# Graph layer kernel: ScalarE's first chunk requests spread over the first column's work, and a fifth chunk buffer in the tail

### Which function is being tuned?

```python
# layer 0: gates, with adj used twice (mask and recency), so squared
messages = x @ W_msg + b_msg
q, k = messages @ W_q, messages @ W_k
probs = sigmoid(q @ k.T / sqrt(128) + gate_bias)
aggregated = (probs * adj * adj) @ messages
updated = relu(concat([x, aggregated], 1) @ W_upd + b_upd)
x1 = layernorm(x + layernorm(updated) * ln_gamma + ln_beta)
# layer 1: normalised hop
a_hat = adj + eye
d = rsqrt(sum(a_hat, -1))
h = (a_hat * d[:, None] * d[None, :]) @ x1
out = layernorm(x1 + relu(h @ W + b))
```

### What does the change do?

At the start ScalarE issues only its two requests of chunk 0 ahead of the weight copies; those of chunks 1, 2 and 3 come behind q_hi, k_hi and the first square. The gate bias is loaded by SyncE instead of ScalarE. In the tail a fifth chunk buffer is used, a view of the four tiles of gated squares, filled once all aggregations are done; the tail's chunks go round five buffers. The output tiles that lay there go: the scaled rows lie in degp and rows_sb, and the normalised rows are written in place over them, so that scaling a column waits until the store of the column two before it has landed.

```diff
@@ -32,6 +32,7 @@
 KEPT_BACK = 7
 SPLIT_V = (1, 3)
 NAT = 4
+EXTRA = 1
 
 MID = dict(cols=-20, beta=-16, evac0=-3, deg=0, evac1=1, deg_rd=1, upd=3, rows=3, rows_rd=4, relu=5, stat1=7, inv1=8,
            norm1a=12, norm1b=13, gamma=14, affine=16, stat2=18, inv2=18, norm2a=21, norm2b=22, ya=23, yb=24, x1=24,
@@ -85,9 +86,11 @@
         self.hops_of, self.tiles_of = [], []
         self.chunks = []
         self.kept = []
+        self.first_late = GATES
         for rg in range(NC):
             self.add_range(rg)
         self.tail = len(self.hops_of)
+        self.first_late = len(self.chunks)
         self.add_tail()
         self.visits.sort(key=lambda w: w.last_hop)
         for n, w in enumerate(self.visits):
@@ -108,7 +111,8 @@
 
     def add_chunk(self, block, col):
         n = len(self.chunks)
-        buf = n % NAT
+        past = n - self.first_late
+        buf = n % NAT if past < NAT else past if past < NAT + EXTRA else self.chunks[n - NAT - EXTRA].buf
         older = [m for m, ch in enumerate(self.chunks) if ch.buf == buf]
         if older:
             assert self.tiles[self.chunks[older[-1]].last].v == V - 1
@@ -199,7 +203,9 @@
         k_sb = [sb(f"k_sb{n}", [P, 2, CW], F32R) for n in range(2)]
         m_sb = [sb(f"m_sb{n}", [P, CW]) for n in range(2)]
         q_sb = sb("q_sb", [P, 2, CW], F32R)
-        sq = [sb(f"sq{n}", [P, CW]) for n in range(SQR)]
+        sq_all = sb("sq_all", [P, SQR, CW])
+        sq = [sq_all[:, n, :] for n in range(SQR)]
+        nat.append(sq_all[:, :, :].rearrange("p a (c w) -> p (a c) w", w=CW // A))
         adj_hi = [sb(f"adj_hi{n}", [P, CW], F32R) for n in range(SPLIT)]
         adj_lo = [sb(f"adj_lo{n}", [P, CW], F32R) for n in range(SPLIT)]
         sT = sb("sT", [P, N])
@@ -226,7 +232,8 @@
         vec_rows, ones_row = agg_col[0:1, 0:4 * D], agg_col[0:1, 4 * D:4 * D + P]
 
         y_rows = agg_col[:, :]
-        f_res, f_t, f_o = ([t[:, :] for t in three] for three in (m_sb, sq[0:2], sq[2:4]))
+        f_res, f_t = ([t[:, :] for t in two] for two in (m_sb, (degp, rows_sb)))
+        f_o = f_t
 
         acc = ctx.enter_context(nc.psum_tensor("acc", [P, CW], F32))
         hop_ps = ctx.enter_context(nc.psum_tensor("hop_ps", [P, CW], F32))
@@ -235,7 +242,7 @@
         const_in, made, vec_ps, vec_done, wt_ps, wt_rd, wg_ps, wg_rd = sems(
             "const_in", "made", "vec_ps", "vec_done", "wt_ps", "wt_rd", "wg_ps", "wg_rd")
         first_in, yl_kept, yl_in, sd_rd, rs_rd, o_late = sems("first_in", "yl_kept", "yl_in", "sd_rd", "rs_rd", "o_late")
-        nat_in = sems(*(f"nat_in{n}" for n in range(NAT)))
+        nat_in = sems(*(f"nat_in{n}" for n in range(NAT + EXTRA)))
         k_in, m_in, q_in = sems("k_in0", "k_in1"), sems("m_in0", "m_in1"), sems("q_in0", "q_in1")
         x_in, xT_kept, k_kept, m_kept = (sems(n + "0", n + "1") for n in ("x_in", "xT_kept", "k_kept", "m_kept"))
         q_kept, y_kept, x1_kept = sems("q_kept", "y_kept", "x1_kept")
@@ -344,6 +351,10 @@
                 src = by_slot(f_o[1][a * BLK:(a + 1) * BLK, :])[:, half * KT // 2:(half + 1) * KT // 2, :]
                 eng.dma_start(dst, src).then_inc(out_done[1], DMA)
 
+        def load_extra(eng, parts):
+            eng.wait_ge(agg_done, GATES)
+            load_chunk(eng, plan.first_late + NAT, parts)
+
         @block.sync
         def _(sp):
             def load_x(c):
@@ -401,6 +412,8 @@
 
             load_x(0)
             load_chunk(sp, 0, (0, 1))
+            sp.dma_start(gb_col[:, :], gate_bias.rearrange("(a b) -> a b", b=1).to_broadcast([P, 1])
+                         ).then_inc(const_in, DMA)
             for dst, src in ((w_1, W1), (w_ut, W_upd[0:D, :]), (w_ub, W_upd[D:2 * D, :])):
                 sp.dma_start(dst[:, :], src).then_inc(const_in, DMA)
             for n, src in enumerate((ln_gamma, ln_beta, b1, b_upd)):
@@ -411,6 +424,8 @@
                 load_chunk(sp, n, (0, 1))
             for step in range(STEPS):
                 rg, at = divmod(step, RANGE)
+                if step == GATES:
+                    load_extra(sp, (0, 1))
                 for t in plan.tiles_of[step]:
                     if t.v == V - 1 and (n := plan.chunks[t.chunk].then) >= 0:
                         sp.wait_ge(turned, t.n + 1)
@@ -698,8 +713,9 @@
 
             def scale_z(c):
                 act.wait_ge(z_ps, c + 1)
-                act.wait_ge(agg_done, GATES)
-                act.wait_ge(o_rd, max(0, c - 1))
+                act.wait_ge(deg_ps, NC)
+                act.wait_ge(x1_rd, 2 * NC)
+                act.wait_ge(out_done[c % 2], A * DMA * (c // 2))
                 for k in range(KT):
                     last = nc.scalar.activation(f_t[c % 2][:, tile_at(k)], lg[c % 2][:, tile_at(k)], ACT.Copy,
                                                 scale=dinv[:, c * KT + k:c * KT + k + 1])
@@ -707,7 +723,6 @@
 
             def norm3(c):
                 act.wait_ge(inv3, c + 1)
-                act.wait_ge(out_done[c % 2], A * DMA * (c // 2))
                 normalise(f_o[c % 2], f_t[c % 2]).then_inc(o_rd, 1)
 
             def last_root():
@@ -716,7 +731,6 @@
 
             def last_norm():
                 act.wait_ge(inv3, NC)
-                act.wait_ge(out_done[1], A * DMA * (NC // 2 - 1))
                 normalise(f_o[1], f_t[1], HALVES[0]).then_inc(o_rd, 1)
                 act.wait_ge(o_late, 1)
                 store_half(act, 1)
@@ -724,10 +738,7 @@
             for dst, src in ((w_q, W_q), (w_k, W_k), (w_msg, W_msg)):
                 act.dma_start(dst[:, :], src).then_inc(first_in, DMA)
             act.dma_start(bm_col[:, :], b_msg.rearrange("(d o) -> d o", o=1)).then_inc(first_in, DMA)
-            act.dma_start(gb_col[:, :], gate_bias.rearrange("(a b) -> a b", b=1).to_broadcast([P, 1])
-                          ).then_inc(first_in, DMA)
-            for n in range(NAT):
-                load_chunk(act, n, (2, 3))
+            load_chunk(act, 0, (2, 3))
             act.wait_ge(made, 5)
             act.wait_ge(wt_ps, 1)
             nc.scalar.activation(in_h[7][:, 3 * D:5 * D], lg[1][:, 0:2 * D], ACT.Copy).then_inc(wt_rd, 1)
@@ -735,8 +746,12 @@
             nc.scalar.activation(w_g, lg[1][:, 0:D], ACT.Copy).then_inc(wg_rd, 1)
             m_columns(0)
             q_hi(0)
+            load_chunk(act, 1, (2, 3))
             k_hi(0)
+            load_chunk(act, 2, (2, 3))
             square(0)
+            load_chunk(act, 3, (2, 3))
+            act.wait_ge(const_in, 8 * DMA)
             for t in plan.hops_of[0]:
                 if t.split >= 0:
                     high(t)
@@ -771,6 +786,7 @@
                 if (c := at_mid("evac1", step)) is not None:
                     evacuate(c, 1)
                     if c == NC - 1:
+                        load_extra(act, (2, 3))
                         nc.scalar.activation(warm[:, :], eps_col[:, :], ACT.Sqrt)
                 if (c := at_mid("relu", step)) is not None:
                     relu(c)
@@ -949,7 +965,7 @@
                 last.then_inc(z_ps, 1)
 
             pe.wait_ge(made, 5)
-            pe.wait_ge(first_in, 5 * DMA)
+            pe.wait_ge(first_in, 4 * DMA)
             nc.tensor.transpose(lg[1][:, 0:D], w_q, ident[:, :])
             nc.tensor.transpose(lg[1][:, D:2 * D], w_k, ident[:, :]).then_inc(wt_ps, 1)
             x_columns(0)
@@ -959,7 +975,7 @@
             pe.wait_ge(wg_rd, 1)
             k_columns(0)
             m_rows(0)
-            pe.wait_ge(const_in, 7 * DMA)
+            pe.wait_ge(const_in, 8 * DMA)
             nc.tensor.matmul(acc[:, 0:4 * D], ones_row, vec_rows, start=True, stop=True).then_inc(vec_ps, 1)
             logits(0)
             for step in range(STEPS):
@@ -1086,7 +1102,7 @@
 
             def last_rows():
                 t = f_t[1]
-                dve.wait_ge(o_rd, NC - 2)
+                dve.wait_ge(out_done[1], A * DMA * (NC // 2 - 1))
                 for half in range(2):
                     dve.wait_ge(z_ps, NC + half)
                     for k in HALVES[half]:
@@ -1106,7 +1122,6 @@
                 nc.vector.scalar_tensor_tensor(out=nmr[:, :], in0=mv[:, :, 0], scalar=-1.0, in1=rs[:, 0:KT],
                                                op0=ALU.mult, op1=ALU.mult).then_inc(inv3, 1)
                 dve.wait_ge(inv3, NC)
-                dve.wait_ge(out_done[1], A * DMA * (NC // 2 - 1))
                 for k in HALVES[1]:
                     last = nc.vector.tensor_scalar(f_o[1][:, tile_at(k)], t[:, tile_at(k)], rs[:, k:k + 1], nmr[:, k:k + 1],
                                                    ALU.mult, ALU.add)
```

### Where does the old version spend its time?

How to read it: one execution, slowest core, us unless ns; L and a number is a source line. 1 busy time by engine, 2 the same in 40 slices (tenths; PEclk the granted TensorE clock), 3 DMA queues, 4 the chain that set the end, 5 groups by cost and what they waited for, 6 DMA issues and landing times.

```text
span 2640.6 us, 26275 instructions
## 1 busy us (share of the span) xinstructions
PE 2542.8 (96%) x8362; PEld 1530.4 (58%) x8362; DVE 1728.7 (65%) x1903; ACT 1416.5 (54%) x1611; POOL 1961.6 (74%) x1649
## 2 busy tenths in 40 slices
PE   5999999999999999999999999999999999999997
PEld 3555655565566566655666566665656565666443
DVE  3776776577657766676657666575566565665776
ACT  3666675466556655575456644465444466444123
POOL 3777698669887888698877878778778688886132
PEclk9999999989999999999999999999999999999999
DMA  9999998979979998797789889897897987788997
GB/s 239 263 263 266 239 243 240 208 173 237 254 183 230 229 267 189 206 249 221 219 220 219 204 208 248 218 221 187 211 240 188 237 194 188 201 210 195 257 287 168
DMA packets 495025, 588.82 MB, mean 223 GB/s; under 512 B 18340, under 2 KB 453544, under 8 KB 494888
## 3 DMA queue, kind: packets, MB, share of 16 engines
q10 hardware_dynamic: 243040, 315.59, 46.6%
q1 hardware_dynamic: 251848, 271.55, 42.0%
HBM read 548.80 MB, written 38.27 MB: 222 GB/s over the span
## 4 chain that ended last, share of the span: by engine, by line
PE 58%; POOL 14%; issue 4%; DMA 1%; DVE 1%; SPq 1%; ACT 1%; DVEq 0%; POOLq 0%; ACTq 0%
PE acc L866 17%; PE hop_ps L896 16%; PE lg L847 13%; PE hop_ps L903 10%; POOL degp L469 6%; POOL degp L471 5%; DMA nat<-in_adj 1%; POOL adj_lo L475 1%; DVE stats L1048 0%; PE hop_ps L915 0%; PE hop_ps L926 0%; PE hop_ps L925 0%; DVEq L1049 0%; POOL rs L517 0%; POOL sd L515 0%
## 5 line engine op out<-in xcount | busy, mean ns | idle before, releaser
L1012 DVE TENSOR_TENSOR sq<-lg,sq 128x1024 f32<-128x1024 f32 x512 | 624.5, 1220 | 785.4 <-ACT lg L648 785.0
L847 PE MATMUL lg<-q_sb,k_sb 128*128 128x512 f32 x3072 | 993.1, 458 | 16.0 <-DVE sq L1012 15.2
L1005 DVE STREAM_TRANSPOSE adjT<-nat 128x1024 f32<-128x1024 f32 x800 | 960.0, 1223 | 40.0 <-DMA nat<-in_adj 35.8
L866 PE MATMUL acc<-sq,m_sb 128*128 128x512 f32 x2048 | 971.8, 597 | 0.0
L648 ACT ACTIVATE lg<-lg,small 128x1024 f32<-128x1024 f32 x512 | 555.2, 1084 | 694.3 <-PE lg L847 679.0
L847 PEld LDWEIGHTS lg<-q_sb,k_sb 128*128 128x128 f32 x3072 | 578.7, 189 | 359.6 <-issue 228.8
L469 POOL TENSOR_TENSOR degp<-degp,adjT 128x512 f32<-128x512 f32 x496 | 637.5, 1285 | 55.6 <-DVE adjT L1005 13.6
L475 POOL TENSOR_TENSOR adj_lo<-adjT,adj_hi 128x1024 fp32r<-128x1024 f32 x210 | 498.0, 2378 | 227.7 <-ACT adj_hi L655 227.4
L471 POOL TENSOR_TENSOR degp<-degp,adjT 128x512 f32<-128x512 f32 x496 | 636.6, 1283 | 38.9
L866 PEld LDWEIGHTS acc<-sq,m_sb 128*128 128x128 f32 x2048 | 388.8, 191 | 345.8 <-issue 311.0
L644 ACT ACTIVATE sq<-adjT 128x1024 f32<-128x1024 f32 x512 | 537.8, 1050 | 93.5 <-DVE adjT L1005 81.7
(11 more groups left out here) (101 smaller groups left out, 750.9 us busy)
## 6 DMA issues: line engine op xcount, KB each, us to landing
nat<-in_adj SPq DMA_DIRECT2D x400, 512.0 KB, 7.4
nat<-in_adj ACTq DMA_DIRECT2D x400, 512.0 KB, 10.0
k_sb<-k_split ACTq DMA_DIRECT2D x56, 1024.0 KB, 9.9
m_sb<-messages ACTq DMA_DIRECT2D x56, 512.0 KB, 11.4
y_s<-y_split SPq DMA_DIRECT2D x21, 512.0 KB, 11.9
k_split<-k_sb SPq DMA_DIRECT2D x8, 1024.0 KB, 8.5
q_split<-sT SPq DMA_DIRECT2D x14, 512.0 KB, 10.3
q_sb<-q_split ACTq DMA_DIRECT2D x14, 512.0 KB, 11.3
```

What stands on the lines that cost most here:

```text
L847: last = nc.tensor.matmul(lg[g % 2][:, bank(slot)], k_sb[j % 2][:, kp, tile_at(2 * t.v + slot)], q_sb[:, qp, bank(h)], start=(kp == 0 and ...
L866: last = nc.tensor.matmul(acc[:, bank(h)], m_sb[j % 2][:, tile_at(2 * t.v + slot)], sq[g % SQR][:, bank(slot)], start=(at in (0, V) and sl ...
L1005: nc.vector.transpose(adjT[t.n % RING][:, :].rearrange("p (k c s) -> p k c s", k=2, s=BLK), nat[ch.buf][:, :, 2 * t.v * BLK:(2 * t.v + 2) ...
L1012: nc.vector.tensor_tensor(sq[g % SQR][:, :], lg[g % 2][:, :], sq[g % SQR][:, :], ALU.mult).then_inc(gated, 1)
```

### What were the times without the change?

| what | before |
|---|---|
| time, median of three | 2638.58 us |
| profiled execution, its time / its span | 2642.46 / 2640.6 us |
| TensorE busy share of the span | 96% |
| VectorE, ScalarE, GpSimd | 65%, 54%, 74% |
| chain that ended last: TensorE / GpSimd / waiting for adj chunks | 58% / 14% / 1% |
| HBM traffic, mean | 222 GB/s |
| two chunk requests of ScalarE at 42.50 us, time to issue | 1.09 us |
| DMA, 2500 to 2540 us | share 1.10, 300 GB/s |
| output store in the tail, median from issue to landing | 11.7 us |
| VectorE's transposes from 2200 us on, waiting for chunks | 11.0 us in 3 waits |

### What was predicted before the run?

The prediction saw two places that matter: the first 40 us, and the tail, where TensorE and chunk loads are nearly even. 2638.6 - 8 (start) - 5 (tail) = 2625.6 us; it predicted 2626, 8 in 10 between 2619 and 2633.

### Did it help?

The kernel needs nearly the same time, 0.19% less.

The change took 2632.56 us at the median of 22 runs (2625.55 to 2636.03), beside 2636.96 us for the kernel before in as many runs (2629.14 to 2645.39). The ratio is 0.9981, with a 95% interval of 0.9973 to 0.9990: 5 us faster (4.4 by the two medians), where 13 were forecast. Run again beside other runs of before, the change gave 0.9984 (0.9973 to 0.9996).

The account below looks back on a forecast made before the run.

Parts of the forecast that it names:

- The start: First 40 us: weight copies behind two requests instead of eight, column products nearly 10 us earlier; 8 us counted as saved.
- the price of ScalarE's later requests: Start: six requests go between ScalarE's works; two cost 1.1 us where the queue has room, one or two pairs before first sigmoid.
- a full queue: Start, ScalarE's six later requests: nothing saved there; with store waits of 3 us in five columns, 2646 us; slower given 0.03.
- The tail: After the last gate: fifth buffer gives 7 us, most later chunk waits go, waits for output stores count against it; 5 us net.
- The shift of the start lives on: After the start: TensorE has hardly a gap from 60 to 210 us, so the 8 us saved should last.

### Why was the prediction wrong in its size?

The change was forecast at 13 us faster (8 at the start and 5 in the tail); it is 5 us faster (0.9981, interval 0.9973 to 0.9990), and 4 in the second comparison. The direction held, the size did not: by marks in the profiles both terms were too large, the start's far more. That the time, 2632.56 us, still lies within 2619 to 2633 is luck: the range was counted from 2638.6 us for the kernel before, which took 2636.96 in the 22 runs; 0.9981 of 2638.6 would be 2633.6. The chance of 0.86 was put on more than 0.2% faster, and the measured 0.19% is just short of that.

**The start: the step that failed is the price of ScalarE's later requests.** The forecast said that a pair costs 1.1 us where the queue has room, and that one or perhaps two pairs lie ahead of the first sigmoid. It named a full queue only as the way to a slower kernel. The first part held: with two requests ahead of them, the weight copies' table load moved from 22.56 to 11.34 us and the logits from 35.59 to 25.40. But all three pairs stood ahead of the first sigmoid and began within about 6 us (19.25, 23.07 and 25.27 us), and they took 0.86, 2.08 and 9.08 us to issue. The third is the main cause of the missing gain: with that pair given to SyncE and nothing else changed, the first sigmoid began at 27.46 us instead of 35.73 and 30.69 in two profiles of the change, and the kernel took 2623.8 us, 0.9950 of before (0.9936 to 0.9963), so 8 to 9 us less than the change. The 8 us of the forecast were there to be had; the change kept about 3. (This is read from the end of the first range, in few profiles: 286.13 and 283.11 us with the old start, 284.6 on average; 275.55 to 285.81 with the new one, where the four with three pairs on ScalarE average 281.9 and the one with the pair moved is the 275.55.)

That ScalarE is held by its own queue, which drains slowly, and not by the act of issuing, is inferred from the first profile of the change. At 19.25 us the two instructions took 0.86 us, and the only chunk requests that ScalarE had made before, chunk 0's, had landed (its first tile, which waits for all four, was turned at 16.53). At 25.27 us four requests had gone out within 6 us. The DMA engines were full from 25 to 40 us (shares of 1.04 to 1.10), but that alone does not hold an issuing engine: while ScalarE's third pair hung, SyncE issued three requests at 27.64, 28.02 and 28.68 us in 0.34 to 0.62 us each, and at 41.26 us, with the share at 1.16, ScalarE's next pair took 0.86 us. No run varied the number of requests under way by itself. The Trainium skill, DMA: Bandwidth & Descriptors, section "Issuing engines are not separate DMA queues", says that requests of all issuing engines end on the same 16 DMA engines, and that issuing from several only saves the sequencer's time for it, "which is usually small relative to the DMA itself". This place is an exception to the "usually": issuing two requests took 9.08 us of ScalarE, where its chunk requests of the first 45 us landed at a median of 13.6 us after their issue.

A second price was not in the sum: while ScalarE was held, TensorE idled from 30 to 35 us, and then its granted clock was 0.50 (1.2 GHz) for 10 us. With the pair moved, it was 0.66 in one window of 5 us and 1.00 around it, as in the kernel before (0.66 from 45 to 50 us).

**The tail: the buffer was sized about right, the stores were not.** The forecast gave 7 us to the fifth buffer, hoped for up to 10, and took off a part for scaling that now waits for a store. With the buffer and output tiles of their own, the stretch from the last update to the end is 186.8 us, against 195.7 and 193.7 in two profiles without a fifth buffer, so 8 us shorter; the kernel took 2625.06 us, 0.9957 of before, 6 to 7 us less than the change. VectorE's waits for chunks, 11.0 us, went to none. But with the rows written in place the stretch stands at 190.8 to 192.8 us in four profiles, so that costs 5 us, and 3 are left of the 5 forecast. The wait itself, 3.47 us in the first profile of the change, was within the 1 to 4 us foreseen; what was too small is what follows from it. In one output column the store landed 15 us after its last request, in a queue that also carries the chunks, and the wait ran through ScalarE, GpSimd and VectorE to a stop of TensorE of 4.15 us, after which two groups took 2.9 us more at a granted clock of 0.73 and 0.58 (3.78 and 3.06 instead of 1.98 and 1.95). With tiles of their own TensorE waited 0.49 us at that place.

**The shift of the start lives on: right, as far as seven profiles show.** In six of them the order of the ends of the first range (275.55 to 286.13 us) is the order of the last updates (2430.57 to 2444.89). The seventh is the first profile of the change: of the 14 us between it and the profile before, 8.8 arose between 286 and 798 us, where the change does nothing. That stretch took 512.1 us before, 503.3 in this profile, and 512.1 in the second of the change. TensorE stops near 450 and 650 us in all three (2.7 to 4.1 and 2.5 us), but in this one its granted clock stayed at 1.00 behind both, where it was down to 0.76 and 0.50 at 450 and to 0.50 and 0.82 at 650 in the other two. So the 8.8 us belong to the execution, not to the change.

**Open.** The start's part alone gave 0.9982 (5 us) and the tail's part alone 0.9974 (7 us), and both together no more than either. The marks of the profiles put each part at about 3 us, which fits the 5 together; why the runs of each part alone gave more is not explained.

### What carries over to other kernels?

An engine that computes should issue a request only where its earlier ones have surely drained, or not at all: three pairs begun within 6 us cost ScalarE 0.86, 2.08 and 9.08 us. An engine with nothing else to do is the better place: SyncE was held for 20 us by its eight requests, and the kernel was 8 to 9 us faster for it. Reusing a tile in place moves the wait for its store from the last step of a chain to the first; price it by the stop at the end of the chain, with the clock after it, not by the wait itself. And where single executions differ by 10 us, compare stages by marks in several profiles before a gain is put down to the change.

### What did the runs show of the hardware?

Three like pairs of requests (2 x 512 KB), begun within 6 us, took ScalarE 0.86, 2.08 and 9.08 us to issue; in another execution the third pair took 6.33 us. While the third hung, SyncE issued requests of 512 KB and 1 MB in 0.34 to 0.62 us. After a stop of 8.90 us at the start TensorE's granted clock was 0.50, and in the tail a stop of 4.15 us was followed by granted clocks of 0.73 and 0.58 and 2.9 us of extra time in the two groups behind it. Executions of one kernel differ by 10 us (2625.55 to 2636.03) with no code changed; 8.8 us of the difference between two profiles lay between 286 and 798 us, where one kept the full granted clock behind stops at about 450 and 650 us and the other did not. In the first 25 us two products of the same work took 3.78 and 3.67 us in one execution and 1.98 and 1.96 us in another, at a granted clock that reads 1.00 in both.
